# An attention layer's prologue in another order

## The chip, the cores and the metric

The kernel runs on all 8 cores of one Trainium2 chip. Each core takes two of the sixteen batches and runs the same program; no core waits for another. The metric is the device time in microseconds of the slowest core. A core has five engines with queues of their own: PE (TensorE, matrix products), DVE (VectorE), ACT (ScalarE), POOL (GpSimd), and SP (SyncE), which here only issues transfers. They wait for each other by semaphores that the program writes out by hand.

## The reference

x is 16 x 512 x 512 float32, adj a 0/1 mask of the same shape, the weights 512 x 512, with 16 heads of 32 columns:

```
h = relu((x - mean(x)) / sqrt(var(x) + 1e-5))
q, k, v = h @ Wq + bq, h @ Wk + bk, h @ Wv + bv
scores = q k^T / sqrt(32), -inf where adj == 0
out = x + softmax(scores) v @ Wo + bo
```

## The kernel before

**Precision.** A float32 product is made of rounded parts. Each weight W is split into w_hi (a rounded copy, made by ACT) and w_lo (W minus w_hi, made by POOL and DVE in halves), and so is h. A projection of 512 columns into one PSUM bank is the sum of hi by hi, hi by lo and lo by hi over four chunks of 128: 12 products of TensorE.

**Stages.** A batch has four groups of four heads. A group g has a first pass, in which PE makes the scores tile by tile ("max" products, L995) and DVE adds the mask and takes each row's maximum (L779), 16 times; and a second pass, in which PE makes the scores transposed, with the mask (L1018) and minus the row maximum as extra rows of the product (L1019), ACT takes the exponential (L655), and PE multiplies by v (L1043). The first pass of group g + 1 and the projections of group g + 2 are woven between the second pass of group g. q and k are first written as parts, and 12 transfers of SP copy them into "stacks", a layout that a product can read (L393). The row maxima of a group are transposed by PE, split by ACT and DVE into top_hi and top_lo, and copied into the last two rows of a stack by two transfers.

**The prologue** has no earlier group to lie beside. Its items stand in the list PROLOGUE (L69) and every engine goes through this list in order: h is the transposition of a normalised tile of x (PE L966, then ACT L599 to h_hi, DVE L793 to h_lo), q and k a projection (PE L941, ACT L596, DVE L789), b the transposition of a column of the mask (PE L971, ACT L616 to mask_k), w and v projections of v for tiles 0, 1 and 2, 3 (ACT L607), m the maxima's transposition. Beside items 12, 13 and 14 stand the 16 maxima of group 0 (PROLOGUE_MAXIMA), cut between the three parts of each projection. The prologue uses four PSUM banks in turn, so that item n waits until item n - 4 has been read.

Ahead of the list DVE takes the statistics of x for tiles 0, 1 and 2, 3 (L742, L745), POOL makes 1/sqrt of the variance (L536, L538), and DVE rescales all four tiles (L760). Then POOL makes its halves of wq_lo and wk_lo (L531), two memsets that write ones into the other stacks (L544), wv_lo and wo_lo. In the list DVE makes its half of wq_lo ahead of item 2, its half of wk_lo and the mask's conversion from int32 (L769) ahead of q and k's low parts. ACT makes w_hi of q, k, v and o ahead of items 0, 4, 6 and 12. PE keeps itself busy with 60 small products at the start and 24 ahead of the first q (L1107); the first q waits for all four h_lo and for wq_lo.

**Queues.** SP issues x, Wq in two parts, Wk, adj in four, Wv; waits for wq_lo; issues Wo (into the buffer that Wq had been in) and bo; then the 12 transfers of stack 0, when k's low part is there, and the 12 of stack 1; then the four rows of x of batch 1. ACT issues the two rows of maxima of group 0 (L638).

Of the kernel before, what the change touches and what calls it, by code (L numbers as in the profile page):

```python
# [23 lines left out]
ALU = mybir.AluOpType  # L24
# [44 lines left out]
PROLOGUE = list("hhhhqkqkbbbbwwvmv")  # L69
# [8 lines left out]
PROLOGUE_MAXIMA = {12: range(6), 13: range(6, 12), 14: range(12, 16)}  # L78
# [89 lines left out]
def build_kernel(nc, x, adj, Wq, bq, Wk, bk, Wv, bv, Wo, bo, out):  # L168
# [38 lines left out]
    with ExitStack() as ctx:  # L207
# [70 lines left out]
        first_w_in, first_var, first_rstd, stack_ones = map(sem, ["first_w_in", "first_var", "first_rstd", "stack_ones"])  # L278
# [89 lines left out]
        def _(sp):  # L368
# [37 lines left out]
            Wq_chunks = Wq.rearrange("(c p) n -> p c n", p=P)  # L406
            sp.dma_start(staged("q")[:, 0:2, :], Wq_chunks[:, 0:2, :]).then_inc(first_w_in, DMA)
            sp.dma_start(staged("q")[:, 2:, :], Wq_chunks[:, 2:, :]).then_inc(w_in["q"], DMA)
            sp.dma_start(staged("k"), Wk.rearrange("(c p) n -> p c n", p=P)).then_inc(w_in["k"], DMA)
# [3 lines left out]
            sp.wait_ge(w_split["q"], 2)  # L413
            sp.dma_start(staged("o"), Wo.rearrange("(c p) n -> p c n", p=P)).then_inc(w_in["o"], DMA)
            sp.dma_start(bo_all[:, :], bass.AP(tensor=bo.tensor, offset=bo.offset,
                                               ap=[[0, P], [1, D]])).then_inc(bo_in, DMA)
            count = 0
            for n, kind in enumerate(PROLOGUE):
                count += kind in "hqkm"
                if kind == "k":  # L420
                    group = PROLOGUE[:n].count("k")
                    stack(group, count, (parts, attn_hi)[group], first=(group == 0))

            sp.wait_ge(stack_ones, STACK_SLOTS - 1)
# [43 lines left out]
        def _(pool):  # L468
# [58 lines left out]
            def weights_lo(name):  # L527

                pool.wait_ge(w_hi_done, 1 if name == "q" else WEIGHTS_HI[name])
                chunks = slice(0, C - VECTOR_CHUNKS[name])  # L530
# [695 lines left out]
```

## Time and profile before

| | us |
|---|---|
| median of three runs | 274.92 (273.99 to 297.79) |
| the profiled execution | 273.86 |
| its span on the slowest core (2) | 272.1 |
| spans of the eight cores | 269.1 to 272.1 |
| PE busy | 246.6 (91%) |
| DVE busy | 171.6 (63%) |
| POOL busy | 152.8 (56%) |
| ACT busy | 130.8 (48%) |

The span runs from the first to the last instruction of a core. Busy times of engines overlap. A line of the timeline gives start, duration, engine, line of the kernel, operation, what is written and read, and a count; where lines are merged, the duration is that of all together. All times of a timeline are counted from the start of the span.

### The profile page before, as it was taken

The page shows a single profiled execution, that of the slowest core. Times are in us where ns is not written, and L with a number is a line of the kernel's source. Part 1 is how long each engine was busy: PE and PEld are TensorE (multiplying, and loading weights), DVE is VectorE, ACT ScalarE, POOL GpSimd, SP SyncE. Part 2 cuts the span into 40 slices and gives each one's busy share as a digit, 9 for nine tenths or more (in the row PEclk, how much of TensorE's full clock was granted, in tenths as well). Part 3 has the DMA queues.
Part 4 walks back from the last instruction along what each step waited for, and adds up shares of the span by engine and source line. Part 5 has one row for each costly group of instructions (what it writes and reads, how often), then busy time and mean ns, then how long its engine had stood idle before and what let it go on. Part 6 is the DMA issues. An engine that isn't in the chain of part 4 may idle for free.

```text
span 272.1 us, 3893 instructions; the slowest of 8 cores (269.1 to 272.1 us)
## 1 busy us (share of the span) xinstructions
PE 246.6 (91%) x1269; PEld 146.2 (54%) x1269; DVE 171.6 (63%) x359; ACT 130.8 (48%) x229; POOL 152.8 (56%) x118
## 2 busy tenths in 40 slices
PE   7199899799899999985899999999999799998995
PEld 7187687564356555533366565565545266522563
DVE  2799396357777877679757145724697968353144
ACT  1444621245446654563364647444853433486630
POOL 5428660026934990798058834885399539875200
PEclk9869999889999999999799999999999999999999
DMA  6996687302700671080005400368227201110004
GB/s 139 308 313 207 144 203 176 100 0 53 182 2 0 150 201 43 13 203 20 0 0 136 102 0 0 76 159 219 91 51 163 63 1 39 45 39 0 2 0 154
DMA packets 15116, 25.82 MB, mean 95 GB/s; under 512 B 2412, under 2 KB 2680, under 8 KB 15096
## 3 DMA queue, kind: packets, MB, share of 16 engines
q1 hardware_dynamic: 15008, 25.55, 36.1%
q8 instruction: 10, 0.16, 0.2%
q14 instruction: 10, 0.08, 0.1%
q10 hardware_dynamic: 88, 0.02, 0.0%
HBM read 10.75 MB, written 2.10 MB: 47 GB/s over the span
## 4 chain that ended last, share of the span: by engine, by line
PE 66%; DVE 12%; DMA 5%; ACT 4%; issue 4%; SPq 4%; POOL 3%; ACTq 0%; DVEq 0%
PE work L941 20%; PE max L995 9%; PE score L1018 9%; PE value L1043 9%; PE score L1019 8%; DVE max L779 4%; SPq L393 3%; DVE newton L812 2%; DMA stacks<-top_lo 2%; DMA x_sb<-in_x_dram 2%; PE score L941 2%; PE work L1052 2%; ACT probs L655 1%; POOL wk_lo L531 1%; DVE top L779 1%
## 5 line engine op out<-in xcount | busy, mean ns | idle before, releaser
L779 DVE CUSTOM_DVE_ANT_0 max<-max,mask_q 128x512 f32<-128x512 f32 x128 | 87.1, 709 | 52.2 <-PE max L995 40.7
L655 ACT ACTIVATE probs<-score 128x512 f32<-128x512 f32 x128 | 74.7, 598 | 58.1 <-PE score L1019 53.4
L1019 PE MATMUL score<-stacks 98*128 98x512 f32 x128 | 73.7, 591 | 0.0
L524 POOL TENSOR_TENSOR prob_sum<-prob_sum,probs 128x512 f32<-128x512 f32 x49 | 63.7, 1327 | 5.2 <-ACT probs L655 5.0
L517 POOL TENSOR_TENSOR prob_sum<-probs 128x512 f32<-128x512 f32 x28 | 36.3, 1318 | 50.9 <-ACT probs L655 27.7
L1018 PE MATMUL score<-mask_k,identb 128*128 128x512 bf16 x128 | 50.4, 393 | 5.5 <-DMA stacks<-top_lo 3.6
L995 PE MATMUL max<-stacks 96*128 96x512 f32 x128 | 50.7, 412 | 3.9 <-DVE top L779 3.9
L1018 PEld LDWEIGHTS score<-mask_k,identb 128*128 128x128 bf16 x128 | 12.5, 97 | 47.6 <-issue 32.1
L995 PEld LDWEIGHTS max<-stacks 96*128 96x128 f32 x128 | 24.2, 192 | 18.4 <-DVE top L779 13.9
L1043 PE MATMUL value<-probs,v_sb 128*32 128x512 f32 x256 | 34.0, 603 | 0.0
L1019 PEld LDWEIGHTS score<-stacks 98*128 98x128 f32 x128 | 25.9, 203 | 0.1
L596 ACT ACTIVATE parts<-work,bias_cols 128x512 fp32r<-128x512 f32 x14 | 9.6, 687 | 32.9 <-PE work L941 32.9
L812 DVE SCALAR_TENSOR_TENSOR newton<-newton,attn 128x512 f32<-128x512 f32 x8 | 17.1, 2141 | 7.1 <-POOL newton L489 7.0
L779 DVE DVE_READ_ACCUMULATOR2_ANT top<- 128x1 f32 x128 | 18.0, 141 | 0.0
L500 POOL TENSOR_TENSOR attn_lo<-attn,attn_hi 128x512 fp32r<-128x512 f32 x4 | 5.1, 1286 | 21.7 <-ACT attn_hi L679 21.7
L941 PE MATMUL work<-h_hi,wq_hi 128*128 128x512 f32 x28 | 12.4, 444 | 0.5 <-ACT mask_k L616 0.5
L607 ACT COPY v_sb<-work 128x512 f32<-128x512 f32 x7 | 4.1, 587 | 17.1 <-PE work L941 17.1
L1043 PEld LDWEIGHTS value<-probs,v_sb 128*32 128x32 f32 x256 | 5.4, 108 | 12.5 <-issue 11.2
L941 PE MATMUL work<-h_lo,wq_hi 128*128 128x512 f32 x28 | 11.9, 425 | 0.0
L941 PE MATMUL work<-h_hi,wq_lo 128*128 128x512 f32 x28 | 11.8, 420 | 0.0
L941 PE MATMUL work<-h_hi,wk_hi 128*128 128x512 f32 x28 | 11.1, 397 | 0.6 <-POOL wk_lo L531 0.6
L494 POOL TENSOR_TENSOR attn<-newton,recip 128x512 f32<-128x512 f32 x7 | 10.4, 1480 | 2.1 <-DVE newton L812 2.1
(141 smaller groups left out, 385.5 us busy)
## 6 DMA issues: line engine op xcount, KB each, us to landing
stacks<-parts SPq DMA_DIRECT2D x84, 128.0 KB, 2.3
x_sb<-in_x_dram SPq DMA_DIRECT2D x12, 256.0 KB, 5.3
stacks<-attn_hi SPq DMA_DIRECT2D x12, 128.0 KB, 2.4
probs<-in_L_gnn_Wq_dram SPq DMA_DIRECT2D x2, 512.0 KB, 8.0
probs<-in_L_gnn_Wk_dram SPq DMA_DIRECT2D x1, 1024.0 KB, 11.1
res<-in_adj_dram SPq DMA_DIRECT2D x4, 256.0 KB, 11.0
prob_sum<-in_L_gnn_Wv_dram SPq DMA_DIRECT2D x1, 1024.0 KB, 15.0
probs<-in_L_gnn_Wo_dram SPq DMA_DIRECT2D x1, 1024.0 KB, 9.3
```

The source lines that it names most:

```text
L494: pool.tensor_tensor(attn[:, g % 2, :], newton[:, :], recip[:, :], ALU.mult).then_inc(attn_scaled, 1)
L517: pool.tensor_tensor(prob_sum[:, j, :], probs[:, 0, j, :], probs[:, 1, j, :], ALU.add).then_inc(add_done, 1)
L524: pool.tensor_tensor(prob_sum[:, j, :], prob_sum[:, j, :], probs[:, s % 2, j, :], ALU.add).then_inc(add_done, 1)
L596: act.activation(part_hi[kind] if source is None else source[kind], bank_[:, :], ACT.Identity, bias=bias[kind][:, nth:nth + 1]).then_inc(h ...
L655: act.activation(probs[:, s % 2, j, :], score_bank[j % 2][:, :], ACT.Exp, scale=SCALE).then_inc(exp_done, 1)
L779: dve.tensor_tensor_reduce(scores[:, :], scores[:, :], mask_q[:, t, :], 1.0, NEG_MAX, ALU.add, ALU.max, top[:, j * T + t:j * T + t + 1]).t ...
L812: dve.scalar_tensor_tensor(newton[:, :], newton[:, :], -2.0, attn[:, g % 2, :], ALU.add, ALU.mult).then_inc(newton_ready, 1)
L941: mm = pe.matmul(to[:, :], lhs, rhs, start=(n == 0), stop=(n == len(pairs) - 1))
L995: pe.matmul(max_bank_of(phase, g, n)[:, :], q_stack[0:3 * DH, slot, j, t * P:(t + 1) * P], k_stack[0:3 * DH, slot, j, :], start=True, stop ...
L1018: pe.matmul(to[:, :], identb[:, :], mask_k[:, s, :], start=True, stop=False)
L1019: pe.matmul(to[:, :], k_stack[0:3 * DH + 2, slot, j, s * P:(s + 1) * P], q_stack[0:3 * DH + 2, slot, j, :], start=(j in MASKED_LATER[u][s] ...
L1043: mm = pe.matmul(value_bank[DH * j:DH * (j + 1), :], v_sb[:, s, h * DH:(h + 1) * DH], probs[:, s % 2, j, :], start=(s == 0), stop=(s == T ...
```

## The change

The prologue's items are put in another order, and several pieces of work with them:

- the four mask transpositions (b) go behind the three v projections that carry the maxima; the mask's conversion goes behind q and k's first low parts;
- DVE rescales tiles 0 and 1 ahead of the statistics of tiles 2 and 3, and these later, at item 2;
- POOL makes the two memsets ahead of the second 1/sqrt, its half of wq_lo only when all rescalings are done, and no part of wk_lo, which DVE now makes in two halves;
- Wk is loaded in two transfers and rounded in two halves; ACT issues the load of Wo, at item 7; SP issues bo behind the stacks, and the rows of batch 1 only when the maxima's two rows have landed;
- ACT rounds Wq ahead of item 2 and Wo ahead of item 9;
- the 12 products of a q, k, v or w projection are grouped by operand, and in the prologue each third of q and k waits for its own operands; v's last third waits for wv_lo;
- the second warm-up is 36 products ahead of item 2 in place of 24 ahead of item 4.

```diff
-PROLOGUE = list("hhhhqkqkbbbbwwvmv")
+PROLOGUE = list("hhhhqkqkwwvbbbbmv")
-PROLOGUE_MAXIMA = {12: range(6), 13: range(6, 12), 14: range(12, 16)}
+PROLOGUE_MAXIMA = {8: range(6), 9: range(6, 12), 10: range(12, 16)}
-WEIGHTS_HI = {"q": 2, "k": 3, "v": 4, "o": 5}
-VECTOR_CHUNKS = {"q": 2, "k": 2, "v": 0, "o": 0}
-Q_LO_AT, CONVERT_AT = 2, 4
-WARM_UP = (60, 24, 0)
+WEIGHTS_HI = {"q": 2, "k": 4, "v": 5, "o": 6}
+CONVERT_AT = 6
+WARM_UP = (60, 36)
+FIRST_LN = {"stats": 8, "moments": 10, "var": 11, "applied": (5, 6, 12, 13)}
...
@@ SP
-            sp.dma_start(staged("k"), Wk.rearrange("(c p) n -> p c n", p=P)).then_inc(w_in["k"], DMA)
+            for name, W in (("q", Wq), ("k", Wk)):
+                chunks = W.rearrange("(c p) n -> p c n", p=P)
+                sp.dma_start(staged(name)[:, 0:2, :], chunks[:, 0:2, :]).then_inc(first_w_in[name], DMA)
+                sp.dma_start(staged(name)[:, 2:, :], chunks[:, 2:, :]).then_inc(w_in[name], DMA)
...
-            sp.wait_ge(w_split["q"], 2)
-            sp.dma_start(staged("o"), Wo.rearrange("(c p) n -> p c n", p=P)).then_inc(w_in["o"], DMA)
...
                             if first:
                                 sp.wait_ge(work_full, T)
+                                sp.wait_ge(rows_in, 2 * DMA)
...
@@ POOL
             pool.tensor_tensor(rstd[:, 0:2], var_eps[:, 0:2], minus_half[:, 0:2], ALU.pow).then_inc(first_rstd, 1)
-            pool.wait_ge(ln_step, 2 * T + 1)
-            pool.tensor_tensor(rstd[:, 2:4], var_eps[:, 2:4], minus_half[:, 2:4], ALU.pow).then_inc(rstd_ready, 1)
-            for name in "qk":
-                weights_lo(name)
-
-            pool.wait_ge(w_split["k"], 2)
+            pool.wait_ge(first_rstd, 1)
             for slot in range(1, STACK_SLOTS):
                 pool.memset(stacks[3 * DH:P, slot, 0, :, :].bitcast(F32), 1.0).then_inc(stack_ones, 1)
             pool.wait_ge(stack_ones, STACK_SLOTS - 1)
+            pool.wait_ge(ln_step, FIRST_LN["var"])
+            pool.tensor_tensor(rstd[:, 2:4], var_eps[:, 2:4], minus_half[:, 2:4], ALU.pow).then_inc(rstd_ready, 1)
+
+            pool.wait_ge(ln_step, FIRST_LN["applied"][T - 1])
+            weights_lo("q")
...
@@ ACT
-            weights_at = {0: "q", 4: "k", 6: "v", 12: "o"}
+            weights_at = {2: "q", 4: "k", 6: "v", 9: "o"}
...
+                if n == 7:
+
+                    act.wait_ge(w_split["q"], 2)
+                    act.dma_start(staged("o"), Wo.rearrange("(c p) n -> p c n", p=P)).then_inc(w_in["o"], DMA)
...
@@ DVE
             layernorm_stats(0, (0, 1))
             dve.wait_ge(ln_step, 4)
             dve.tensor_scalar(var_eps[:, 0:2], moments[:, 0:2, 1], EPS, None, ALU.add).then_inc(first_var, 1)
+            dve.wait_ge(first_rstd, 1)
+            layernorm_apply(0, (0, 1))
             layernorm_stats(0, (2, 3))
...
-            dve.wait_ge(first_rstd, 1)
-            layernorm_apply(0)
...
+                if n == 2:
+                    dve.wait_ge(rstd_ready, 1)
+                    layernorm_apply(0, (2, 3))
...
@@ PE
-                    project(bank_, [pair for c in range(C) for pair in
-                                    ((hi[:, c, cols], h_hi[:, c, :]), (hi[:, c, cols], h_lo[:, c, :]),
-                                     (lo[:, c, cols], h_hi[:, c, :]))], part)
+                    project(bank_, [pair for weights, rows in ((hi, h_hi), (hi, h_lo), (lo, h_hi))
+                                    for pair in ((weights[:, c, cols], rows[:, c, :]) for c in range(C))], part)
...
                 if kind in "qk":
-                    if nth == 0:
-                        pe.wait_ge(consts, CONSTS)
-                        warm_up(WARM_UP[1 + "qk".index(kind)])
+
+                    pe.wait_ge(consts, CONSTS)
+                    pe.wait_ge(hi_ready, T)
+                    pe.wait_ge(w_hi_done, WEIGHTS_HI[kind])
+                    do_work(kind, nth, prologue_bank(n), 0)
                     pe.wait_ge(split_ready, T)
+                    do_work(kind, nth, prologue_bank(n), 1)
                     pe.wait_ge(w_split[kind], 2)
+                    do_work(kind, nth, prologue_bank(n), 2)
...
                 if kind == "w":
-                    pe.wait_ge(w_split["v"], 1)
+                    pe.wait_ge(w_hi_done, WEIGHTS_HI["v"])
...
                     for part in range(PARTS):
+                        if part == PARTS - 1:
+                            pe.wait_ge(w_split["v"], 1)
```

## Rows read from the trace of the kernel before

**Rows 1.** Spans and mean granted clock of the cores; core 3.

```profile
core 3: 271.2 us, clock 0.974
```

**Rows 2.** The chain of waits on core 2: start us, us, what.

```profile
11.19 2.72 DVE x_sb L760
...
24.99 5.45 PE score L941 x24
...
46.78 4.40 DMA stacks<-top_lo
```

**Rows 3.** Timeline of PE, core 2: start us, us, then the instruction.

```profile
10.65 1.11 PE L966 MATMUL work<-identf,x_sb 128*128 128x128 f32 x8 [3.65 <-DVE x_sb L760]
...
15.71 2.77 PE L1107 MATMUL value<-identb 128*128 128x128 bf16 x24
18.24 0.62 PE L941 MATMUL work<-h_hi,wq_hi 128*128 128x512 f32 x1
...
30.27 0.62 PE L971 MATMUL work<-identb,mask_q 128*128 128x128 bf16 x8
...
32.33 0.47 PE L941 MATMUL work<-wv_hi,h_hi 128*128 128x512 f32 x1
...
44.25 0.39 PE L941 MATMUL score<-wv_hi,h_lo 128*128 128x512 f32 x1
...
51.23 0.39 PE L1018 MATMUL score<-mask_k,identb 128*128 128x512 bf16 x1 [1.87 <-DMA stacks<-top_lo]
```

**Rows 4.** Instructions of line 760, whole span: shortest, middle and longest duration in ns.

```profile
L760 DVE TENSOR_SCALAR x_sb<-x_sb,moments,rstd x8: 535/541/2707, 10.1 to 82.5; 128x512 f32<-128x512 f32 x8
```

**Rows 5.** Timeline of POOL, core 2, up to 30 us.

```profile
5.71 0.72 POOL L536 TENSOR_TENSOR rstd<-var_eps,minus_half 128x2 f32<-128x2 f32 x1 [1.89 <-DVE var_eps L840]
...
11.27 2.35 POOL L531 TENSOR_TENSOR wq_lo<-probs,wq_hi 128x1024 fp32r<-128x1024 f32 x1
...
21.90 4.01 POOL L544 MEMSET stacks<- 32x2048 f32 x2
27.66 4.57 POOL L531 TENSOR_TENSOR wv_lo<-prob_sum,wv_hi 128x2048 fp32r<-128x2048 f32 x1 [1.75 <-ACT wv_hi L586]
```

**Rows 6.** Timeline of DVE, core 2, up to 27 us.

```profile
8.86 0.69 DVE L742 BATCH_NORM_STATS2 stats<-x_sb 128x6 f32<-128x512 f32 x1 [0.66 <-DMA x_sb<-in_x_dram]
...
9.98 0.17 DVE L843 TENSOR_SCALAR var_eps<-moments 128x2 f32<-128x2 f32 x1
...
14.28 1.27 DVE L793 SCALAR_TENSOR_TENSOR h_lo<-work,h_hi 128x512 fp32r<-128x512 f32 x2
15.48 1.21 DVE L834 TENSOR_TENSOR wq_lo<-probs,wq_hi 128x1024 fp32r<-128x1024 f32 x1
...
19.52 7.01 DVE L769 TENSOR_SCALAR mask_q<-res 128x512 bf16<-128x512 int32 x4
```

**Rows 7.** Timeline of ACT, core 2, up to 34 us.

```profile
25.03 0.69 ACT L596 ACTIVATE parts<-work,bias_cols 128x512 fp32r<-128x512 f32 x1 [2.86 <-PE work L941]
25.61 1.90 ACT L586 CAST wv_hi<-prob_sum 128x2048 fp32r<-128x2048 f32 x1
...
32.01 1.10 ACT L616 ACTIVATE mask_k<-score 128x512 bf16<-128x512 bf16 x2
```

**Rows 8.** Timeline of SP's queue, core 2: the issues of stack 0.

```profile
27.87 7.79 SPq L393 DMA_DIRECT2D stacks<-parts  x12
```

**Rows 9.** Transfers by tile: count, KB each, median us from issue to landing.

```profile
stacks<-parts SPq DMA_DIRECT2D x84, 128.0 KB, 2.3
...
prob_sum<-in_L_gnn_Wv_dram SPq DMA_DIRECT2D x1, 1024.0 KB, 15.0
probs<-in_L_gnn_Wo_dram SPq DMA_DIRECT2D x1, 1024.0 KB, 9.3
...
stacks<-top_lo SPq DMA_DIRECT2D x7, 8.0 KB, 1.9
```

**Rows 10.** Busy us of PE, PEld, DVE, ACT, POOL, then granted clock, DMA share, GB/s.

```profile
54.00:56.00 2.00, 2.00 (x6) 1.53 (x5) 0.76 (x2) 0.00 (x0) 0.00 (x0) 0.50 0.00 0
```

More of the change, by code:

```diff
@@ L277, in build_kernel @@
         first_x_in = [sem(f"first_x_in{t}") for t in range(T)]
-        first_w_in, first_var, first_rstd, stack_ones = map(sem, ["first_w_in", "first_var", "first_rstd", "stack_ones"])
+        first_var, first_rstd, stack_ones = map(sem, ["first_var", "first_rstd", "stack_ones"])
+        first_w_in = {n: sem(f"first_w{n}_in") for n in "qk"}
         first_stack_in = [sem(f"first_stack_in{j}") for j in range(HG)]
@@ L422, in _ @@
                     stack(group, count, (parts, attn_hi)[group], first=(group == 0))
+            sp.dma_start(bo_all[:, :], bass.AP(tensor=bo.tensor, offset=bo.offset,
+                                               ap=[[0, P], [1, D]])).then_inc(bo_in, DMA)
             sp.wait_ge(stack_ones, STACK_SLOTS - 1)
@@ L577, in weights_hi @@
             def weights_hi(name):
-                if name == "q":
-                    act.wait_ge(first_w_in, DMA)
+                if name in "qk":
+                    act.wait_ge(first_w_in[name], DMA)
                     act.copy(w_hi[name][:, 0:2, :], staged(name)[:, 0:2, :]).then_inc(w_hi_done, 1)
@@ L742, in layernorm_stats @@
                     dve.bn_stats(stats[:, t, :], x_sb[:, t, :]).then_inc(ln_step, 1)
-                wait_alone(dve, ln_step, b * LN_STEPS + (2 * tiles[0] + 2))
+                if b == 0 and tiles[0] == 2:
+                    wait_alone(dve, ln_step, FIRST_LN["stats"])
+                else:
+                    wait_alone(dve, ln_step, b * LN_STEPS + (2 * tiles[0] + 2))
                 for t in tiles:
@@ L751, in layernorm_var, with layernorm_apply @@
                 dve.tensor_scalar(var_eps[:, :], moments[:, :, 1], EPS, None, ALU.add).then_inc(ln_step, 1)
-            def layernorm_apply(b):
+            def layernorm_apply(b, tiles=range(T)):
                 if b > 0:
                     dve.wait_ge(rstd_ready, b + 1)
-                for t in range(T):
-                    if b == 0 and t == 2:
-                        dve.wait_ge(rstd_ready, 1)
+                for t in tiles:
                     dve.tensor_scalar(x_sb[:, t, :], x_sb[:, t, :], moments[:, t, 0:1], rstd[:, t:t + 1],
@@ L831, in weights_lo @@
             def weights_lo(name):
-                dve.wait_ge(w_hi_done, WEIGHTS_HI[name])
-                chunks = slice(C - VECTOR_CHUNKS[name], C)
-                dve.tensor_tensor(w_lo[name][:, chunks, :], staged(name)[:, chunks, :], w_hi[name][:, chunks, :],
-                                  ALU.subtract).then_inc(w_split[name], 1)
+                for half in (0, 1) if name == "k" else (1,):
+                    dve.wait_ge(w_hi_done, WEIGHTS_HI[name] - 1 + half)
+                    chunks = slice(half * C // 2, (half + 1) * C // 2)
+                    dve.tensor_tensor(w_lo[name][:, chunks, :], staged(name)[:, chunks, :], w_hi[name][:, chunks, :],
+                                      ALU.subtract).then_inc(w_split[name], 1)
             layernorm_stats(0, (0, 1))
@@ L956, in do_work @@
                         cols = slice((nth + 2) * P, (nth + 3) * P)
-                    project(bank_, [pair for c in range(C) for pair in
-                                    ((h_hi[:, c, cols], w_hi["v"][:, c, :]), (h_hi[:, c, cols], w_lo["v"][:, c, :]),
-                                     (h_lo[:, c, cols], w_hi["v"][:, c, :]))], part)
+                    project(bank_, [pair for rows, weights in ((h_hi, w_hi), (h_lo, w_hi), (h_hi, w_lo))
+                                    for pair in ((rows[:, c, cols], weights["v"][:, c, :]) for c in range(C))], part)
                 if kind == "o":
@@ L1118, in _ @@
                 if kind == "h":
-                    pe.wait_ge(ln_step, 2 * T + 1 + nth + 1)
+                    if nth == 2:
+                        warm_up(WARM_UP[1])
+                    pe.wait_ge(ln_step, FIRST_LN["applied"][nth])
                 if kind in "qk":
-                    if nth == 0:
-                        pe.wait_ge(consts, CONSTS)
-                        warm_up(WARM_UP[1 + "qk".index(kind)])
+                    pe.wait_ge(consts, CONSTS)
+                    pe.wait_ge(hi_ready, T)
+                    pe.wait_ge(w_hi_done, WEIGHTS_HI[kind])
+                    do_work(kind, nth, prologue_bank(n), 0)
                     pe.wait_ge(split_ready, T)
+                    do_work(kind, nth, prologue_bank(n), 1)
                     pe.wait_ge(w_split[kind], 2)
+                    do_work(kind, nth, prologue_bank(n), 2)
+                    seen[kind] = nth + 1
+                    continue
                 if kind == "b":
```

12 lines of the change are left out of this document (3 added, 9 removed).

## The prediction

> **What bounds the kernel now.** I read the spans of the cores first, then the chain of waits, then each engine's own order of time up to 52 us. Core 2 is the slowest with 272.1 us, core 3 follows with 271.2 [rows 1]; the profiled execution took 273.86 us, so 1.76 us lie around the span. It stands 1.06 us under the median of the runs shown, 274.92.
>
> In the chain of waits [rows 2] the reader is to see three things: a rescaling of x that takes 2.72 us, 24 products of the second q and k without a gap (5.45), and 4.40 us of a transfer of the row maxima. TensorE [rows 3] starts its first projection at 18.24, the first product of v at 32.33, the last one before the maxima's transposition at 44.25 (end 44.64, called V), and the first score product at 51.23 (called R). Behind R the order of work is the same in both kernels, so my sum is how much earlier R comes.
>
> Two waits on that way are DVE against POOL. One rescaling takes 535 ns at least and 541 in the middle, but 2707 at most [rows 4]: that one began at 11.19 [rows 2], and POOL's subtraction began at 11.27 and ended at 13.62 [rows 5]. And the four mask conversions took 7.01 us [rows 6], while POOL was in wk_lo and then, from 21.90 to 25.91, in two memsets [rows 5].
>
> **Part 1, up to the end of k's first projection.** Now DVE normalises tiles 0 and 1 as soon as their rstd is there: the power ends at 5.71 + 0.72 = 6.43 [rows 5], DVE goes at 6.46. But POOL's next instructions are now the two memsets, 4.01 us for both [rows 5], from about 6.5. A bound from below: no delay, DVE through at 6.46 + 2 x 0.54 = 7.5. A bound from above: both rescalings behind both memsets, 10.5 + 1.0 = 11.5. The nearest row is 11.19 against 11.27: DVE was 0.08 us ahead and still waited for all of POOL's instruction; here it is only some 0.04 ahead. I take one rescaling after each memset, as the conversions went: tile 0 at 8.6, tile 1 at 10.6.
> The Trainium skill, page "SBUF — State Buffer", section "SBUF: two separate sides", says that the pair of ports is locked by whichever of the two engines starts first, for the whole instruction. By the first half DVE would win here, and the result is rival B; the second half is what the rows show.
>
> From there: statistics 2 and 3, 1.3 us, then 0.6 us to the end of var (9.98 + 0.17 after 8.86 + 0.69 [rows 6]): 12.5. Power 0.8, beside it h_lo 0 and 1 (1.27 for two [rows 6]): 13.7. Rescalings 2 and 3: 14.2 and 14.7. Transposes of a tile 0.55 (1.11 for eight [rows 3]), h_hi 0.6 (ACT's copies of that size: 1.10 for two [rows 7]), h_lo 0.65: h_lo 3 ends at 16.7. POOL's half of wq_lo, held back until the rescalings are done, runs 14.75 to 17.1 (2.35 [rows 5]); DVE's half after it to 18.3, both halves of wk_lo (1.21 each [rows 6]) to 20.65. ACT's halves of wk_hi (1.9 for a whole [rows 7]) are done by 18. TensorE, with terms by operand, starts q at 16.0 with hi by hi, has hi by lo at 17.0 to 17.9, and the last four terms at 18.3. At 0.23 us a product (5.45 for 24 [rows 2]) q ends at 19.25, k at 22.05. If the transposes run at the low clock as the warm-ups at 15.71 did, it is 22.95. I take **22.4**; before it was 24.8 (0.2 ahead of ACT's reading at 25.03 [rows 7]): **2.4 us gained**. The 36 warm-up products cost nothing at 0.08 us each, as they end at 14.2 with tile 2; at the low clock (2.77 for 24 [rows 3]) they end 1.15 later, which is my upper end.
>
> **Part 2, the mask.** q and k of the second group follow without a gap (5.45), and v's product comes at once: the 16 mask transposes, which lay between 30.27 and 32.33 [rows 3], go behind V: **2.06 us gained**. So v starts at 27.85. Is the first stack there? k's hi ends 0.95 after its product (25.72 against 24.8), lo 0.74 later, the three transfers of head 0 take 1.95 (7.79 for 12 [rows 8]) and land 2.3 later [rows 9]: 28.35, against 28.8 for the first maximum's product. It is, by 0.45. The conversions now come after k's lo and with no POOL work: four in 1.5 us, not 7. They end 2.1 after k's hi, while POOL's wv_lo starts 1.94 after it (27.66 [rows 5] against 25.72). The fourth starts 0.2 ahead. Bounds: 0, or all of 4.57 us, of which 1.9 reaches the first maximum and 1.3 V. I take 0, since the lead is larger than the 0.08 that lost. The Wk split adds one issue on SP ahead of adj and Wv, some 0.6 us as a stack's. Adj was there at 19.52 and is now wanted at 24. Wv, issued at 8.0, landed 15.0 later [rows 9] beside Wo; it is now first read at 23.2, with Wo's 1 MB gone from its way: nothing, with 0.4 as the upper end. Wo goes from SP at 16.7 to ACT at about 26.7, behind q's high part of group 1, where it meets the stacks: heads 1 to 3 may come up to 1 us late; I take 0. Bo goes behind both stacks on SP and is read only in batch 1.
>
> **Part 3, the maxima.** v start to V took 12.3 us, 36 projection and 16 maximum products on TensorE with DVE 1.6 us behind its start. DVE is ready at the same distance now; a fourth product waits 0.3 for a bank. V = 27.85 + 12.3 + 0.3 = 40.45.
>
> **Part 4, from V to R.** Before: 51.23 − 44.64 = 6.59. Now ACT copies v (0.59), then four masks at 0.54 (1.10 for two [rows 7]), and only then the maxima's high part: V + 2.75, low part to V + 3.3, the two issues 0.65 apart, the second at V + 4.0. That is 1.85 later than before. But rows of batch 1 now wait for them, so the landing has the queue to itself: 1.9 as in the seven later ones [rows 9], not 4.40. R = V + 5.9, **0.7 gained**. Bounds of the landing: 1.9 and 4.4. The next x is needed some 20 us later, at the statistics of batch 1, so its delay is hidden. TensorE's last v item waits for the second mask copy and ends at V + 4.5, its q part and the first maximum at V + 5.65: full until R.
>
> **The sum.** R = 46.35, gain 4.9. Core 2 also lost time behind R: in 54 to 56 us its granted clock was 0.50 [rows 10], the lower level, after 1.87 us of idle ahead of R. This idle goes; but then core 3 is the slowest, 0.9 under core 2. 273.86 − 4.9 − 0.9 = **268.1 us**. Grouping the terms costs and gives nothing elsewhere: same products, same number of weight loads.
>
> **Rivals.**
> A, the forecast: 0.42.
> B, no lockout at the memsets: tiles 0 and 1 at 7.5, var at 10.15 as now, h_lo 3 at 14.5, wq_lo done at 16.2, k ends at 20.8: 1.6 more, 266.5 us. For it: DVE is first by 0.04. Against: the row with 0.08. It is also what the first half of the page's rule would give. 0.18.
> C, the gain is partly eaten by new meetings: the fourth conversion behind wv_lo (1.3), warm-ups at the low clock (1.15), stack heads behind Wo (1), core 2's dip (0.9) stays. Two or three of them: 270 to 272.3. For it: each margin is under 0.5 us. 0.32.
> D, slower: Wo. ACT waits for it ahead of the second v copy; it must have landed, been rounded (1.9) and the copy made by V, so by 37.9, or 11.2 us after its issue. Before it took 9.3 [rows 9], in other company; now 24 stack transfers fill the same time. Each us beyond 11.2 moves R by one. From 16 us on the kernel is no faster than now, 275 or more. For it: stacks keep the DMA engines mostly busy. Against: only 1 MB beside 3 MB in 16 us. 0.08.
> The Trainium skill, page "DMA: Bandwidth & Descriptors", section "Queues, rings and completion order", says that each DMA engine goes round its queues packet by packet. By it Wo on ACT's queue cannot be starved by SP's, which speaks against D; no row of this profile shows two such queues at once.
>
> **Range and chances.** Two per cent is about what a measurement of this kernel can tell, 5.5 us: under about 269. Of A some 0.27 lies there, of B all 0.18, of C 0.03: 0.48. Within 2%: the rest of A and C and half of D, 0.47. Slower: 0.05. The range goes from B with 1 us more to the upper end of C, 265.5 to 272.3.
>
> **What would show it.** Rescalings of 2 us beside memsets (A) or of 0.54 (B). First projection at 16, k's end at 22.4. Conversions of 0.41 each, first DVE maximum near 29.5. V near 40.5; a landing of the maxima near 1.9. First score at 46.4. Wrong: a stall ahead of the second v copy, a clock of 0.5 between 20 and 45 us, or a first projection not before 18.

## The result and the profile after

The changed kernel takes 277.52 us (median) where the kernel before takes 274.46: ratio 1.0126, 95% interval 1.0079 to 1.0173. It is slower by 1.3%, less than 2%, and the interval excludes a ratio of 1. The times here and in the table below are medians of all executions; the ratios and their intervals leave out those in which one die (four of the eight cores) ran at a lower clock and took longer. The forecast was 268.1 us with a range up to 272.3; the time lies 5.2 us outside it, on the other side of no change. The profiled execution took 277.57 us.

Spans and mean granted clock of the changed kernel's cores; the slowest and the fastest:

```profile
core 2: 270.1 us, clock 0.987
...
core 7: 275.8 us, clock 0.975
```

Timeline of PE, core 7 of the changed kernel:

```profile
16.07 1.90 PE L951 MATMUL work<-h_hi,wq_hi 128*128 128x512 f32 x4 [0.93 <-DVE h_lo L800]
...
28.65 1.07 PE L951 MATMUL work<-wv_hi,h_hi 128*128 128x512 f32 x4
35.27 1.22 PE L1003 MATMUL max<-stacks 96*128 96x512 f32 x2 [5.55 <-DMA stacks<-parts]
36.29 1.91 PE L951 MATMUL work<-wv_hi,h_lo 128*128 128x512 f32 x4
...
48.09 1.09 PE L951 MATMUL score<-wv_lo,h_hi 128*128 128x512 f32 x4
...
54.86 0.39 PE L1026 MATMUL score<-mask_k,identb 128*128 128x512 bf16 x1
```

The first v product comes at 28.65, 3.7 us sooner than on core 2 of before [rows 3]; the forecast was 27.85, and the mean of the eight cores is 27.89. Then PE has nothing to do for 5.55 us: the first maximum waits for head 0 of the stack, which the forecast had landing 0.45 us ahead of need. Over the eight cores this stall is 3.6 to 5.7 us. The first score product comes at 54.86 (53.53 in the mean), 50.68 in the mean of before.

Chain of waits, core 7, at that place:

```profile
26.34 8.88 DMA stacks<-parts
```

Who issued what on core 7, from the timelines of SP's and ACT's queues:

```profile
24.91 9.92 SPq L396 DMA_DIRECT2D stacks<-parts  x12
...
26.13 0.69 ACT L598 ACTIVATE attn_hi<-score,bias_cols 128x512 fp32r<-128x512 f32 x1 [0.23 <-PE score L951]
26.14 0.41 ACTq L631 DMA_DIRECT2D probs<-in_L_gnn_Wo_dram  x1
```

The transfer that PE waited for is head 0's third, issued at 26.34. Wo, 1 MB, had been issued by ACT at 26.14, as the copy ahead of it (q's high part of group 1, 26.13) began and not when it ended. On every core Wo's issue lies 0.2 us ahead of head 0's third transfer, and that transfer lands 0.3 to 0.6 us behind Wo. Busy us of PE, PEld, DVE, ACT, POOL, then granted clock, DMA share, GB/s, core 7:

```profile
27.00:28.00 1.00, 1.00 (x6) 0.81 (x6) 0.61 (x1) 0.00 (x0) 1.00 (x1) 1.00 0.49 113
28.00:29.00 1.00, 1.00 (x6) 0.84 (x5) 0.00 (x0) 0.15 (x1) 1.00 (x1) 1.00 0.01 2
...
30.00:31.00 1.00, 0.00 (x0) 0.00 (x0) 0.33 (x1) 0.00 (x0) 0.68 (x1) 1.00 0.75 199
31.00:32.00 1.00, 0.00 (x0) 0.00 (x0) 0.00 (x0) 0.00 (x0) 0.00 (x0) 1.00 0.51 88
32.00:33.00 1.00, 0.00 (x0) 0.00 (x0) 0.00 (x0) 0.00 (x0) 0.00 (x0) 1.00 0.96 371
...
36.00:38.00 2.00, 2.00 (x7) 1.52 (x6) 1.41 (x4) 0.00 (x0) 0.00 (x0) 0.50 1.07 262
38.00:40.00 2.00, 2.00 (x6) 1.61 (x5) 1.19 (x3) 0.00 (x0) 0.00 (x0) 0.50 1.05 250
```

And the page's part on DMA for 28 to 33 us alone (packets, MB, share; then the issues of that stretch):

```profile
q10 hardware_dynamic: 360, 0.74, 55.8%
...
stacks<-parts SPq DMA_DIRECT2D x6, 128.0 KB, 6.5
```

q10 is ACT's queue. SP's (q1) has no line: from 28 to 33 us not one packet of a stack moved, though SP had issued the third at 26.34 and the page counts six further issues in that stretch. Wo is alone in the DMA engines, and for its first microseconds on this core it doesn't fill them: 2 GB/s from 28 to 29, 199 from 30 to 31, 88 from 31 to 32, and 371 only from 32 on. After the idle the granted clock is 0.50, the lower level (1.2 GHz), from 36 to 40: four products take 1.91 us there, not 1.09.

Rows of DVE on core 7 for two further steps of the forecast, the rescalings and the mask's conversion:

```profile
6.42 4.13 DVE L767 TENSOR_SCALAR x_sb<-x_sb,moments,rstd 128x512 f32<-128x512 f32 x2 [0.91 <-POOL rstd L538]
...
24.80 1.42 DVE L776 TENSOR_SCALAR mask_q<-res 128x512 bf16<-128x512 int32 x4
```

and of POOL:

```profile
6.44 3.83 POOL L541 MEMSET stacks<- 32x2048 f32 x2
...
25.98 4.70 POOL L533 TENSOR_TENSOR wv_lo<-prob_sum,wv_hi 128x2048 fp32r<-128x2048 f32 x1 [9.10 <-ACT wv_hi L588]
```

Its transfers up to 60 us (count, KB each, median us to landing):

```profile
stacks<-parts SPq DMA_DIRECT2D x12, 128.0 KB, 6.3
...
probs<-in_L_gnn_Wo_dram ACTq DMA_DIRECT2D x1, 1024.0 KB, 8.6
...
stacks<-top_lo ACTq DMA_DIRECT2D x1, 8.0 KB, 1.8
```

Before, the median of all 84 transfers of this kind was 2.3 [rows 9].

### The profile page after: what moved, and what is told of

Read it like the earlier page. It is cut to its first block, busy times and chain, and to the rows that moved or that the text cites. A ratio compares the mean times of both kernels' runs of the same rounds, so it can differ in the third digit from the quotient of the medians.

```text
span 275.8 us, 3922 instructions; the slowest of 8 cores (270.1 to 275.8 us)
## 1 busy us (share of the span) xinstructions
PE 249.1 (90%) x1281; PEld 146.7 (53%) x1281; DVE 168.4 (61%) x360; ACT 130.7 (47%) x230; POOL 148.6 (54%) x117
## 4 chain that ended last, share of the span: by engine, by line
PE 68%; DVE 10%; DMA 7%; SPq 6%; ACT 4%; issue 2%; POOL 2%; DVEq 0%; ACTq 0%; POOLq 0%
PE work L951 25%; PE max L1003 11%; PE score L1026 8%; PE score L1027 8%; PE value L1051 8%; SPq L396 5%; DMA stacks<-parts 5%; DVE newton L819 2%; PE work L1060 2%; DVE x_sb L767 2%; DVE max L786 1%; DMA stacks<-top_hi 1%; ACT probs L661 1%; DMA x_sb<-in_x_dram 1%; PE max L1045 1%
## 5 line engine op out<-in xcount | busy, mean ns | idle before, releaser
L1003 PE MATMUL max<-stacks 96*128 96x512 f32 x128 | 52.1, 422 | 12.4 <-DMA stacks<-parts 6.2
L1051 PE MATMUL value<-probs,v_sb 128*32 128x512 f32 x256 | 34.7, 614 | 0.0
L796 DVE SCALAR_TENSOR_TENSOR parts<-work,bias_cols,parts 128x512 fp32r<-128x512 f32 x14 | 10.5, 747 | 3.1 <-ACT parts L598 3.1
L1051 PEld LDWEIGHTS value<-probs,v_sb 128*32 128x32 f32 x256 | 5.5, 109 | 12.5 <-issue 11.2
L533 POOL TENSOR_TENSOR wo_lo<-probs,wo_hi 128x2048 fp32r<-128x2048 f32 x1 | 4.6, 4589 | 12.4 <-ACT wo_hi L588 12.4
L951 PE MATMUL work<-h_hi,wq_hi 128*128 128x512 f32 x28 | 8.9, 445 | 1.4 <-DVE h_lo L800 0.9
L491 POOL TENSOR_TENSOR newton<-newton,recip 128x512 f32<-128x512 f32 x7 | 9.0, 1282 | 1.7 <-ACT recip L677 1.7
```

Source lines behind the costliest of these rows:

```text
L796: dve.scalar_tensor_tensor(lo[kind], bank_[:, :], bias[kind][:, nth:nth + 1], hi[kind], ALU.add, ALU.subtract).then_inc(split_ready, 1)
L951: mm = pe.matmul(to[:, :], lhs, rhs, start=(n == 0), stop=(n == len(pairs) - 1))
L1003: pe.matmul(max_bank_of(phase, g, n)[:, :], q_stack[0:3 * DH, slot, j, t * P:(t + 1) * P], k_stack[0:3 * DH, slot, j, :], start=True, stop ...
L1051: mm = pe.matmul(value_bank[DH * j:DH * (j + 1), :], v_sb[:, s, h * DH:(h + 1) * DH], probs[:, s % 2, j, :], start=(s == 0), stop=(s == T ...
```

## The experiments

Twelve kernels ran, in three groups (e1 to e4, e5 to e8, e9 to e12). Ratios are to the kernel before, timed again beside each group: 274.97, 275.11 and 274.26 us. The other columns are means over the eight cores of the profiled execution, in us: start of the first v product, of the first maximum, of the first score product, and what is left of the span behind that (the rest).

| kernel | time | ratio (95%) | v | max | score | rest |
|---|---|---|---|---|---|---|
| before | | 1 | 31.90 | 32.91 | 50.68 | 219.83 |
| changed | 277.52 | 1.0126 (1.0079, 1.0173) | 27.89 | 33.77 | 53.53 | 220.15 |
| e1_wo_sp_early | 270.59 | 0.9840 (0.9797, 0.9883) | 28.34 | 29.30 | 46.80 | 219.09 |
| e2_wo_sp_mid | 278.35 | 1.0128 (1.0096, 1.0160) | 28.27 | 34.28 | 53.62 | 219.95 |
| e3_before_wo_act | 278.21 | 1.0116 (1.0082, 1.0151) | 32.09 | 36.30 | 54.50 | 219.26 |
| e6_no_wo | 270.61 | 0.9816 (0.9758, 0.9874) | 28.30 | 29.21 | 46.68 | 220.82 |
| e5_wo_quarters | 273.18 | 0.9929 (0.9897, 0.9960) | 28.61 | 29.51 | 48.58 | 220.56 |
| e12_half_wo | 273.88 | 0.9997 (0.9967, 1.0026) | 27.84 | 31.27 | 49.97 | 219.99 |
| e8_wait_all | 273.05 | 0.9944 (0.9909, 0.9979) | 31.54 | 32.45 | 49.89 | 220.15 |
| e9_masks_first | 270.75 | 0.9866 (0.9801, 0.9930) | 30.12 | 31.13 | 47.50 | 220.17 |
| e7_rows_at_once | 274.74 | 0.9982 (0.9956, 1.0007) | 28.65 | 29.55 | 48.87 | 220.27 |
| e4_memsets_late | 270.94 | 0.9845 (0.9801, 0.9889) | 26.48 | 28.38 | 46.26 | 219.66 |
| e10_pool_yields | 265.28 | 0.9666 (0.9622, 0.9710) | 28.19 | 29.10 | 46.57 | 215.32 |
| e11_yields_memsets | 265.36 | 0.9665 (0.9622, 0.9708) | 26.54 | 28.41 | 46.24 | 215.36 |

### Is it Wo, and its queue or its place?

**e1_wo_sp_early.** In the changed kernel Wo's issue moves back to SP, right behind Wv's, when wq_lo is ready.

```diff
@@ SP
             sp.dma_start(staged("v"), ...).then_inc(w_in["v"], DMA)
+            sp.wait_ge(w_split["q"], 2)
+            sp.dma_start(staged("o"), ...).then_inc(w_in["o"], DMA)
@@ ACT
-                if n == 7:
-                    act.wait_ge(w_split["q"], 2)
-                    act.dma_start(staged("o"), ...).then_inc(w_in["o"], DMA)
```

> The changed kernel, but Wo is issued by SP behind Wv, once wq_lo is there (about 18 us), as in the kernel before, and not by ACT at 26.1 us. Theory 1 (the Wo transfer from ACT's queue holds back the transfers of stack 0 behind it: the stall of 5.6 us ahead of the first maximum, and the low clock behind it): the first maximum's product follows the first third of v at about 29.6 us, no third transfer of stack 0 takes over 4 us, first score near 46 to 47, time 268 to 270. Rival (the stacks are slow in themselves now, or the clock and another wait hold): the first maximum stays behind 33 us, time 274 or more.

Measured: 270.59 us, and the stall is gone, but for 0.26 us on core 1. PE's timeline on its slowest core, 2:

```profile
29.33 1.07 PE L949 MATMUL work<-wv_hi,h_hi 128*128 128x512 f32 x4
30.24 0.63 PE L1001 MATMUL max<-stacks 96*128 96x512 f32 x2
...
40.77 1.07 PE L949 MATMUL score<-wv_lo,h_hi 128*128 128x512 f32 x4
...
47.83 0.39 PE L1024 MATMUL score<-mask_k,identb 128*128 128x512 bf16 x1 [0.17 <-DMA stacks<-top_lo]
```

SP's queue there:

```profile
20.03 0.38 SPq L416 DMA_DIRECT2D probs<-in_L_gnn_Wo_dram  x1
25.60 7.81 SPq L396 DMA_DIRECT2D stacks<-parts  x12
```

Wo leaves 5.6 us ahead of the first stack transfer and lands 7.5 us after its issue. So its last 2 us still lie beside the stack, whose transfers land in 2.3 to 2.5 us here. On core 1 Wo took 9.6 us, head 0's third transfer 3.6. This one edit is worth 6.7 us of the first score product: 4.5 at the first maximum (33.77 against 29.30), and 2.3 more behind it, where the changed kernel ran at the lower clock.

**e2_wo_sp_mid.** Wo by SP too, but between the second and third transfer of head 0; ACT's issue is left out as in e1.

```diff
                     for r, pair in enumerate(...):
+                        if first and (j, r) == (0, 2):
+                            sp.wait_ge(w_split["q"], 2)
+                            sp.dma_start(staged("o"), ...).then_inc(w_in["o"], DMA)
```

> The changed kernel, but Wo is issued by SP between the second and the third transfer of stack 0, so at nearly the same moment as ACT issued it, from the queue that issues the stacks. Theory 1a (any queue: 1 MB ahead of the third transfer costs it the time of 1 MB): at 300 GB/s or more the third transfer lands 3.3 to 3.7 us later than alone, the first maximum near 31 to 32, time 271 to 273. Theory 1b (the position alone decides, whatever the queue): as the changed kernel, first maximum at 34 to 35, time 276 to 278. Rival (packets of two queues take turns, and only the sum of bytes counts): the same as 1b.

Measured: 278.35 us, stalls of 3.3 to 6.8 us at the first maximum. SP's queue on core 4:

```profile
25.74 1.38 SPq L399 DMA_DIRECT2D stacks<-parts  x2
27.17 0.59 SPq L398 DMA_DIRECT2D probs<-in_L_gnn_Wo_dram  x1
27.80 8.41 SPq L399 DMA_DIRECT2D stacks<-parts  x10
```

and in its chain of waits:

```profile
27.80 8.85 DMA stacks<-parts
```

The same 8.9 us from issue to landing on one queue as behind another queue's Wo (over the cores 6.0 to 9.6 here, 6.9 to 9.1 in the changed kernel). What decides is the place in time, not the queue.

**e3_before_wo_act.** The kernel before, with nothing of the change but Wo's issue by ACT at item 7 (the lines of e1's diff in the other direction).

> The kernel before with one thing changed: Wo is issued by ACT behind q's high part of group 1 (near 28.4 us), not by SP at 16.7. Theory 1: the transfers of stack 0 issued behind it come some 6 us late, TensorE stalls at a maximum's product between 32 and 38 us, first score 3 to 6 us later, time 277 to 281. Rival (Wo on ACT is harmless in itself): 274 to 275.

Measured: 278.21 us, ratio 1.0116, stalls of 1.8 to 5.0 us at the first maximum. This step of the change alone, without any new order of the prologue, gives the whole loss. The stalls are shorter than in the changed kernel, by 1.8 us in the mean, probably as here the 2.06 us of mask transposes [rows 3] stand between the stack's issue and the first maximum.

**e6_no_wo.** e1 without Wo's load; the output projection works on stale weights.

> The changed kernel with the load of Wo left out (ACT and POOL split what lies in the buffer, which is Wq), so the output's last projection uses the wrong weights. Theory 1 (Wo alone makes the stall): no stall ahead of the first maximum, transfers of stack 0 land in 2.2 to 2.6 us, first score at 46 to 47.5 as with Wo behind Wv, time 268 to 271. Rival (part of the stall is the stacks' own, as they now follow a time in which the queue stood idle): landings over 4 us and a stall over 2 us remain.

Measured: 270.61 us against 270.59. Behind Wv, Wo costs nothing that these runs can tell.

**e5_wo_quarters.** Wo in four loads of 256 KB, one issued by SP behind each head of stack 0.

```diff
+                    if first:
+                        sp.wait_ge(w_split["q"], 2)
+                        sp.dma_start(staged("o")[:, j:j + 1, :], ...[:, j:j + 1, :]).then_inc(w_in["o"], DMA)
...
@@ ACT
-                act.wait_ge(w_in[name], DMA)
+                act.wait_ge(w_in[name], 4 * DMA if name == "o" else DMA)
...
-                    act.dma_start(staged("o"), ...).then_inc(w_in["o"], DMA)
```

> The changed kernel, with Wo issued by SP in four transfers of 256 KB, one behind each head's three transfers of stack 0. Theory 1 (a transfer holds back what is issued behind it, by the time it takes itself): head 0 has nothing ahead, so the first maximum comes at once behind v's first third, no stall over 1 us there; heads 1 to 3 come later, stalls of 0 to 2 us each further on, all together under 4 us; time 269 to 273. Rival (the sum of bytes in these 10 us decides, wherever they stand): head 0 late as well, a stall of 3 us or more ahead of the first maximum, time 275 or more.

Measured: 273.18 us, 0.2 above the expected range. The first maximum doesn't wait (29.51); later waits of 0.5 to 0.7 us stand on some cores, and the maxima's low part lands after 2.1 to 4.2 us, not 1.9, probably since delayed stacks now lie beside it. Dividing the load makes it milder, but not free.

**e12_half_wo.** The changed kernel with only half of Wo's rows loaded, 512 KB, at the same place; the other half is left out.

```diff
-                    act.dma_start(staged("o"), Wo.rearrange(...))
+                    act.dma_start(staged("o")[:, 0:2, :], Wo.rearrange(...)[:, 0:2, :])
```

> The changed kernel with Wo's load by ScalarE at its old place in the order, but with half of its rows (512 KB of 1 MB); the other half is left out, so the output projection works on stale weights. Theory 1 (the stacks issued behind Wo wait until Wo's own packets have moved, so the wait goes by its bytes): ScalarE's load lands in 4 to 5.5 us instead of 6.7 to 8.8, the first maximum waits 0.5 to 2.5 us instead of 3.6 to 5.7, the first score product comes at 50.3 to 51.3 instead of 53.5 and the time is 273.5 to 275.5 us. Theory 2 (the wait is a fixed latency of a load from HBM that lies ahead, whatever its size): the load still lands after 6 us or more, the stall stays at 3 to 5.5 us and the time at 276.5 to 278.

Measured: 273.88 us. The load lands in 4.1 to 6.8 us (6.7 to 8.8 for the whole), the stall is 1.1 to 3.9 us with a mean of 2.4, against 3.6 to 5.7 with a mean of 4.8. In the chain of core 7:

```profile
25.66 5.33 DMA stacks<-parts
```

Half the bytes took 2.5 us off the load's landing in the mean of the cores (5.5 against 7.9 us after its issue), and about as much off the stall. The stall goes by the time that the load takes to land, not by its bytes as such: on cores 2 and 6 the half load took 6.8 us and the stall was 3.8, above the expected 2.5, and on every core head 0's third transfer landed 0.2 to 0.6 us behind the load. The score product at 49.97 is a little ahead of what the first theory gave (50.3 to 51.3), the time within its range; the second theory's 276.5 and more did not come.

### What the other parts are worth

These start from e1, in which nothing is covered by the stall.

**e8_wait_all.** q and k wait for all operands ahead of their first product, as before.

```diff
+                    pe.wait_ge(split_ready, T)
+                    pe.wait_ge(w_split[kind], 2)
                     do_work(kind, nth, prologue_bank(n), 0)
-                    pe.wait_ge(split_ready, T)
                     do_work(kind, nth, prologue_bank(n), 1)
```

> Wo behind Wv, and in the prologue each q and k waits for all its operands ahead of its first product; the products stay grouped by operand. Theory (the early start of q's first third is worth at most what wq_lo comes behind h): first q product 1.5 to 2 us later, end of k 0.3 to 1.5 us later, the same in the first score. Rival (wk_lo sets k's end in either case): no difference in k's end.

Measured: 273.05 us; v comes 3.2 us later, the score product 3.1, more than expected. Of the parts measured here, starting the thirds one by one is the largest gain.

**e9_masks_first.** The masks' transposes ahead of v again; with them ACT rounds Wo at item 13, not 9.

```diff
-PROLOGUE = list("hhhhqkqkwwvbbbbmv")
+PROLOGUE = list("hhhhqkqkbbbbwwvmv")
...
-            weights_at = {2: "q", 4: "k", 6: "v", 9: "o"}
+            weights_at = {2: "q", 4: "k", 6: "v", 13: "o"}
```

> The kernel of e1_wo_sp_early (early orders of the change, Wo by SP behind Wv) with one reordering undone: the mask items stand ahead of v again, so TensorE's mask transposes and ScalarE's mask copies come before v's products. Theory 1 (the two halves of that move nearly cancel): v's first product is later by about 2 us (30.3 us after the start as the mean of the cores against 28.3 of e1_wo_sp_early), the first maximum too (31.3), but ScalarE then has no mask copies between its share of v and top's copy, so that the first score product comes 1.9 us sooner after V than in e1_wo_sp_early; it comes at 46.5 to 47.3 and the time is within 0.7 us of e1_wo_sp_early's 270.6. Theory 2 (the 2.06 us that the move takes from TensorE are a full gain, and the copies on ScalarE lie under a wait that is there anyway): first score at 48.3 to 49.0, time 272.2 to 273.0.

Measured: 270.75 us, not to be told from e1. v is 1.8 us later and the score product 0.7. Of the 1.8 won ahead of v 1.1 is given back behind V, where ACT's four mask copies come ahead of top_hi. The score product at 47.50 is 0.2 above what the first theory allowed.

**e7_rows_at_once.** SP issues x of batch 1 without waiting for the maxima's rows.

```diff
                                 sp.wait_ge(work_full, T)
-                                sp.wait_ge(rows_in, 2 * DMA)
```

> Wo behind Wv, and SP issues the four rows of batch 1 without waiting for the maxima's two rows. Theory (the wait is worth what the maxima's landing lost to 1 MB beside it): top_lo lands in 3 to 4.6 us, not 1.8, the first score comes 1 to 2.7 us later than with the wait, and time is 0.5 to 2.5 us more. Rival (the rows are through before the maxima are issued, since SP is free at 42): landing as with the wait, no difference.

Measured: 274.74 us. Transfers up to 55 us on core 3:

```profile
x_sb<-in_x_dram SPq DMA_DIRECT2D x4, 256.0 KB, 4.0
...
stacks<-top_lo ACTq DMA_DIRECT2D x1, 8.0 KB, 4.3
```

An 8 KB transfer beside four of 256 KB takes 4.3 us, much as before [rows 2] (2.5 to 4.4 over the cores), and 1.8 without them. The score product is 2.1 us later, of which 0.3 was there at v already, so the wait is worth 1.8 to 2.1. The time moves by 4.1, above the expected 0.5 to 2.5: 1.2 more stand in the mean rest, and 0.8 in neither column.

**e4_memsets_late.** POOL's two memsets behind its half of wq_lo.

```diff
             pool.tensor_tensor(rstd[:, 0:2], ...).then_inc(first_rstd, 1)
-            pool.wait_ge(first_rstd, 1)
-            for slot in range(1, STACK_SLOTS):
-                pool.memset(...).then_inc(stack_ones, 1)
...
             weights_lo("q")
+            pool.wait_ge(w_split["q"], 2)
+            for slot in range(1, STACK_SLOTS):
+                pool.memset(...).then_inc(stack_ones, 1)
```

> As the kernel with Wo on SP behind Wv, and POOL's two memsets moved behind its half of wq_lo (from about 16 us on). Theory (the memsets hold DVE's first two rescalings for 4 us, and what hangs on them): the rescalings take 0.54 us each, first projection at 14 to 14.5, 1.3 to 2 us less than with the memsets ahead, 266.5 to 268.5. Rival (the chain over wq_lo and wk_lo on DVE and POOL sets the first projections' end anyway): less than 0.5 us between the two.

Measured: 270.94 us, no gain, where 266.5 to 268.5 was expected. The rescalings on core 3:

```profile
6.45 1.00 DVE L765 TENSOR_SCALAR x_sb<-x_sb,moments,rstd 128x512 f32<-128x512 f32 x2 [0.91 <-POOL rstd L540]
```

They take 1.00 us for both, not 4.13, and the first q product comes at 14.5 in the mean, 2.8 us sooner; v 1.9 sooner, the score product only 0.5. On cores 2 to 4 the stack is now issued while Wo (landing 12.0 us after its issue on core 3) is still under way, and the first maximum waits 2.1 to 3.0 us. In the chain of core 3:

```profile
22.77 6.33 DMA stacks<-parts
```

### A near-tie at 116 us

In e1 the rest was 215.0 and 217.4 us on cores 7 and 0, and 218.6 to 221.5 on the others. At 116 us DVE has one operation with two SBUF inputs (L817, newton) while POOL adds up probabilities without a gap. DVE, core 2 of e1:

```profile
116.27 6.78 DVE L817 SCALAR_TENSOR_TENSOR newton<-newton,attn 128x512 f32<-128x512 f32 x1
```

POOL, there:

```profile
112.53 8.73 POOL L528 TENSOR_TENSOR prob_sum<-prob_sum,probs 128x512 f32<-128x512 f32 x7
121.18 1.32 POOL L504 TENSOR_TENSOR attn_lo<-attn,attn_hi 128x512 fp32r<-128x512 f32 x1
```

PE, there:

```profile
126.49 0.79 PE L1001 MATMUL max<-stacks 96*128 96x512 f32 x1 [3.88 <-DVE top L784]
```

DVE, core 0 of e1:

```profile
115.71 0.67 DVE L817 SCALAR_TENSOR_TENSOR newton<-newton,attn 128x512 f32<-128x512 f32 x1
```

POOL, there:

```profile
112.00 10.59 POOL L528 TENSOR_TENSOR prob_sum<-prob_sum,probs 128x512 f32<-128x512 f32 x7
```

Which of the two began first can be read from the single additions. POOL, core 2:

```profile
116.23 1.30 POOL L528 TENSOR_TENSOR prob_sum<-prob_sum,probs 128x512 f32<-128x512 f32 x1
```

POOL, core 0:

```profile
115.69 3.19 POOL L528 TENSOR_TENSOR prob_sum<-prob_sum,probs 128x512 f32<-128x512 f32 x1
```

On core 2 POOL's addition began 0.04 us ahead of newton, and DVE was held for five instructions, until POOL paused at 122.5. On core 0 the addition began 0.02 ahead, yet newton took 0.67 and the addition 3.19 in place of 1.3. Newton's start lies 0.01 to 0.05 us behind that of an addition on all eight cores of e1 and all eight of before; it went through on two of them (cores 0 and 7 of e1, by 0.02 and 0.01) and was held on others with 0.02. PE pays 3.9 us on core 2.

**e10_pool_yields.** e1, and POOL waits at this one point until DVE has done newton and the mask's conversion behind it.

```diff
+                    if (b, g, s, j) == (0, 2, 3, 0):
+                        pool.wait_ge(mask_ready, 2 * T)
                     pool.wait_ge(exp_done, u * SCORES + (s * HG + j + 1))
```

> The kernel of e1_wo_sp_early with one wait more: at one point behind the first score product (group 2, part 3 of the first batch, about 118 us after the start) GpSimd waits with its next addition until VectorE is through with the scaled mask that this group needs. Theory 1 (VectorE's small operation with two SBUF inputs is held for 6.78 us by GpSimd's additions that follow one another without a gap, TensorE then idles about 4 us, and which cores escape is decided by chance): with the gap that operation takes at most 2 us on every core, the time from the first score product to the end is 215 to 217 us on all cores (219.1 in the mean of e1_wo_sp_early, 213.7 to 223 over the cores), and the time is 265.0 to 267.5 us. Theory 2 (the held operation is not what the slow cores lose their time by; another later wait takes its place): the operation is short, but the rest stays at 218.5 to 220 in the mean and the time within 1 us of 270.6.

Measured: 265.28 us, ratio 0.9666: 5.3 us less than e1 (4.8 by the two ratios), and the rest is 213.0 to 217.4 on every core. DVE, core 2:

```profile
114.31 1.79 DVE L819 SCALAR_TENSOR_TENSOR newton<-newton,attn 128x512 f32<-128x512 f32 x1
116.02 1.42 DVE L776 TENSOR_SCALAR mask_q<-x_sb 128x512 bf16<-128x512 int32 x4
```

POOL, there:

```profile
110.58 4.97 POOL L530 TENSOR_TENSOR prob_sum<-prob_sum,probs 128x512 f32<-128x512 f32 x4
117.52 3.74 POOL L530 TENSOR_TENSOR prob_sum<-prob_sum,probs 128x512 f32<-128x512 f32 x3 [1.97 <-DVE mask_q L776]
```

POOL stands idle for 1.97 us and the kernel is shorter for it. Newton still waits for one addition (1.79 against 0.67), within the expected 2 us; the rest comes out a little wider than the expected 215 to 217. The guard isn't part of the change; before had the same 6.8 us on every core (longest newton 6760 to 6775 ns), so its gain would be open to both kernels.

**e11_yields_memsets.** e4 with the same guard.

> e10_pool_yields with GpSimd's two memsets of the stacks behind its issue of Wq's low part as in e4_memsets_late, so that VectorE's rescalings are not held. Theory 1 (what e4_memsets_late won at q, about 2 us, and at the first score product, 0.5 us, passes through once the late near-tie is gone): first score product at 46.2 and the time 0.3 to 1.0 us below that of e10_pool_yields. Theory 2 (stacks meet Wo again once q and k end earlier, and what is won at q is lost at the first maximum): stalls of 2 to 3 us on two to four cores at the first maximum, first score product within 0.3 us of e10_pool_yields' and the time the same or up to 1 us longer on the slowest core.

Measured: 265.36 us, the same as e10. Score product 0.3 sooner in the mean, but cores 3, 4 and 6 wait 3.8, 1.4 and 1.4 us for the stack. The score product is where the first theory had it (46.2), but its gain in time (0.3 to 1.0) didn't come; the time went as the second theory had it, with one stall above its 2 to 3 us and two below.

## Why the prediction was wrong

**The step that failed** is in Part 2: Wo "meets the stacks: heads 1 to 3 may come up to 1 us late; I take 0". The stall measured 3.6 to 5.7 us, and it stood at head 0. Two things were wrong in the step. The first is Wo's place. The forecast had it issued at about 26.7, behind ACT's high part and behind all three transfers of head 0 (out by 26.04 in its sum). It went out as the high part began, at 25.37 in the mean of the cores (26.14 on core 7), and the third transfer at 25.58 (26.34), so that head 0 stood behind it too. The second is the price: I took the meeting as a small sharing of engines. The rows show no sharing: SP's queue moved nothing for 5 us. With it the landing of head 0's third transfer went from the forecast's 2.3 us behind its issue to 8.88, which the margin of 0.45 could not take. The idle then brought the lower clock, 2.3 us more, which no part of the sum had. What the order alone is worth, with the whole of Wo just behind head 0's third transfer, no run shows; with a quarter of it there (e5_wo_quarters) the first maximum did not wait.

The rivals missed it as well. C had "stack heads behind Wo (1)", a wait of the stack for Wo at a fifth of its size. D had Wo late for ACT's second v copy from 11.2 us on; Wo landed in 8.6 and ACT never waited for it. A time of 275 or more had only D behind it, with 0.08, for a mechanism that was not the one at work (more than 2% slower got 0.05; the 0.47 for within 2% was nearly all A and C), and against D stood a rule of the Trainium skill, page "DMA: Bandwidth & Descriptors", section "Queues, rings and completion order": each DMA engine takes its queues in turn, packet by packet. By that rule the stack on SP's queue and Wo on ACT's would, as an estimate, each have moved about half of the packets between 28 and 33 us. The trace doesn't agree: 360 packets of ACT's queue and none of SP's. Whether the engines took no turns, or SP's packets were not yet there to be taken, is open; and e2_wo_sp_mid, with everything in one queue, gave the same hold. I used the rule for Wo, to say that SP's queue can't starve it, and didn't ask the question the other way round.

**Steps that held.**
- The memsets lock out the rescalings: 4.13 us for two on core 7; forecast 10.6 for the end, measured 10.55. On cores 4 to 7 one rescaling came behind each memset, as forecast; on cores 0 to 3 the first waited for both (3.85 us) and the second ended at up to 11.2. DVE began 0.02 us ahead of the first memset on all eight cores and had to wait on all. The Trainium skill, page "SBUF — State Buffer", section "SBUF: two separate sides", has the pair of ports go to the engine that starts first. By the start times of these traces that does not come out: DVE lost with a lead of 0.08 us [rows 2, rows 5] and of 0.02, and at 116 us it went through on two cores where POOL's record begins 0.01 and 0.02 us earlier. So starts this close in a trace don't tell who is held.
- First q product 16.0 forecast, 16.61 in the mean. v at 27.85, measured 27.89.
- Conversions in 1.5 us, measured 1.42, ending 0.2 us after POOL's start at 25.98, unhindered by it.
- v to V in 12.6 us: where no stall lies in between (e1, core 2) it is 41.84 − 29.33 = 12.5.
- V to R in 5.9 us with a landing of 1.9: 54.86 − 49.18 = 5.7 in the changed kernel, landing 1.8.

**What was too large by itself.** Take Wo out of the way, and R is 46.80 against the forecast's 46.35, but the time is 270.6 and not 268.1: 1.6% gained, not the 2.5% that the forecast was under 274.92. 0.45 of the 2.5 us is R. The rest I had at 220 for the slowest core; it was 221.5 on core 2 of e1, one of those which lose the near-tie at 116 us, and that core was also 1 us later than the mean at v. Its late start cannot be settled from these runs: first q product of the same kernel varies by 1.4 us over the cores.

**Order of worth**, at the first score product: thirds that start one by one 3.1 us; the maxima's rows without batch 1's loads beside them 2.1; masks behind v 0.7; Wo among the stacks −6.7. These were each measured from e1 and overlap: alone they sum to 5.9, together e1 has 3.9 over the kernel before.

**Open.** Why SP's queue moved nothing while Wo was under way. SP's own issuing was held up as well: its 12 issues took 9.92 us and not 7.79 [rows 8], and one of them alone took 2.25 where the others took 0.6 to 0.9. Why Wo moved at 2 to 199 GB/s from 28 to 32 us on core 7 and at 371 thereafter: the half load of e12_half_wo had 242 and 217 GB/s from 27 to 29 us on core 7. That all eight cores load Wo at the same moment is not the reason in the profiled execution: by the start times in its trace cores 0, 3, 4 and 6 began within 0.3 us of each other, and core 7 906 us after core 0, when none of the others was running; yet its load took 8.6 us, and that of core 2, alone as well, 6.7. And where the 2 us went that e7_rows_at_once lost beside its score product.

## What to carry to other kernels

A large load that is not urgent belongs where nothing urgent is issued for as long as it takes, here behind Wv, 5.6 us ahead of the stacks (it took 6.1 to 9.6 us there in e1, and up to 12.0 in e4_memsets_late, where the stacks met it again); moving it to another engine's queue doesn't take it out of the way. When a transfer is moved, ask which transfers are issued just behind it, in any queue, and price the next needed one at the whole time of the load (here 8.9 us to landing in place of 2.3, behind 1 MB), not at a share of it; then add what the idle does to TensorE's clock. An operation of VectorE with two SBUF inputs beside a gapless row of GpSimd's is worth one wait on GpSimd's side, if GpSimd has slack there.

## What the hardware showed that I had not expected

- A transfer of 128 KB issued 0.2 us behind a load of 1 MB on another queue took 8.88 us to land, and 0.6 us behind it on the same queue (e2) 8.85; without it 2.3.
- A load of 1 MB from DRAM, alone in the DMA engines for most of its time, landed in 6.7 to 8.8 us over the cores.
- DVE's newton was held not for one instruction of POOL's but for all that followed without a gap: 6.78 us across five. On two cores it took 0.67, and then it was POOL that was held: 10.59 us for its seven additions and not 8.73.
- 5.5 us of idle in the middle of the prologue put the granted clock to 0.50 for over 4 us of full work.
